# Scratch arrays, the weights' place in the queue and the first values' projection in a gated cross-attention kernel

## The chip, the cores and the metric

The kernel runs on one core of one Trainium2 chip. A core has five engines that run their own instruction lists and meet at semaphores: TensorE (PE; "PEld" is its loading of the fixed operand), VectorE (DVE), ScalarE (ACT), GpSimd (POOL) and SyncE (SP). Transfers between the chip's memory and the core are DMAs. SP and ACT issue them here, each in the order of its own list, and 16 DMA engines carry them out. The metric is the device time of the kernel in microseconds (us).

## The reference, cut to what matters

There are 8 batches of x (256 rows of 128) and of a context (512 rows of 128). Each batch goes through cross-attention with 16 heads of 8 numbers, then through a layer of 8 experts of which each row uses two.

```python
def attention(query, key, value, mask, W_Q, W_K, W_V, W_O):       # query: the normalised x
    Q, K, V = split_heads(query @ W_Q.T), split_heads(key @ W_K.T), split_heads(value @ W_V.T)
    scores = where(mask, -inf, Q @ K.T / sqrt(8))                 # 16 heads, 256 x 512
    return merge_heads(softmax(scores) @ V) @ W_O.T
def experts(x):                                                    # x: normalised again
    topk_p, topk_i = top_k(softmax(x @ Wg), 2)
    return sum(p * (relu(x @ W1[e] + b1[e]) @ W2[e] + b2[e]) for p, e in zip(topk_p, topk_i))
x = x + tanh(g_xattn) * attention(layernorm(x), ctx, ctx, ...)
x = x + tanh(g_ffn) * experts(layernorm(x))
```

The mask of the inputs is False everywhere.

## The kernel before, in words

**Pipeline.** The kernel advances in steps of 16 slots. In a step, up to five batches are at work: `p` (normalise, project q and k), `a` (maxima of the scores, values), `b` (scores, exponentials, weighted values), `c` (output projection, routing, first experts), `d` (the other experts, store). Each engine has a `step` function with the same slots; the first steps and the last are written out, the middle ones are a loop. With batch 0 as `a` the step is the second one; with batch 0 as `b`, the third; with batch 1 as `b`, the fourth.

**Stacks.** The products of q and k are made in bfloat16, with each number split into three parts (`q_parts`, `k_parts`: the leading part and two rests). Six products of parts give the score, so each head has 6 terms of 8 rows, 48 rows in all, in `q_stack` and `k_stack`, rows 0 to 47 for one head of a pair and 64 to 111 for the other. Two more rows (48, 49) of `q_stack` take the negated maximum of the scores, in two parts, against rows of ones in `k_stack`, so that `scores` gives the score less its maximum.

**How a stack is made.** PE projects (`project_q` at slot 3, `project_k` at slot 6), ACT copies the result out, POOL splits it in four operations (`split_full`; for batch 0 it is shared between ACT, DVE and POOL), and SP writes the parts to a scratch array in the chip's memory (`write_parts`, three DMAs that hold the six terms between them) and reads the terms back as rows (`read_stack`, two DMAs for each of q and k and each half of the pairs). For batch 0 ACT's queue does this for q. The scratch arrays are laid out by term, head of the pair, row of the head: a read of one head takes six blocks that lie apart, of 8 rows each.

**Maxima.** `max_scores` on PE makes the scores in turn for 8 pairs of heads and 2 tiles of rows (16 products in a batch, v = 0 to 15, at slots 4 to 15 of one step and 0 to 3 of the next), `reduce_max` on DVE takes their maxima. After v = 7 DVE negates and splits the first half's maxima, PE transposes them (`transpose_max`, slot 12), DVE copies them (`copy_maxT`, slot 13), and SP sends them through `max_scratch` into `q_stack` (`max_rows`). `scores` of the next step's slot 0 waits for that. For batch 0 the first 12 products rotate over three buffers (`ROTATED`), and `scores` of batch 0 also waits until all 12 have been reduced.

**Order on SP.** SP works through its list in order; a wait holds all that is behind it. In `step`: second stack reads of `a`; context and mask of `p`; maxima of `b`, second half; the experts' weights, in the step in which batch 0 is `b`; for batch 0 as `a` the maxima's first half; scratch writes of `p`; first stack reads of `p`; maxima of `a`, first half; store of `d`. `project_out` of batch 0 (slot 8 of the next step) waits for all weights.

**Branch.** PE reads a flag (is any mask set) and branches before the second step; the list without the mask is the one that runs.

## Time and profile before

| what | us |
|---|---|
| median of 3 runs (403.6 to 404.9) | 404.81 |
| the profiled execution, its own time | 404.38 |
| its span, first to last instruction | 402.2 |
| PE busy | 349.4 (87%) |
| DVE busy | 265.5 (66%) |
| ACT busy | 221.2 (55%) |
| POOL busy | 70.5 (18%) |

The span is 2.2 us shorter than the execution's time; the rest lies around it. Busy times are averages over unlike stretches: the first 80 us fill the pipeline and hold most of the standstill, the rest is PE at work nearly without a break. A row of the timeline gives start, duration, engine, line, operation, what it writes and reads, how many, and in square brackets the idle time of the engine ahead of it and what ended it.

### The profile page before, as it was taken

The page shows a single profiled execution, that of the slowest core. Times are in us where ns is not written, and L with a number is a line of the kernel's source. Part 1 is how long each engine was busy: PE and PEld are TensorE (multiplying, and loading weights), DVE is VectorE, ACT ScalarE, POOL GpSimd, SP SyncE. Part 2 cuts the span into 40 slices and gives each one's busy share as a digit, 9 for nine tenths or more (in the row PEclk, how much of TensorE's full clock was granted, in tenths as well). Part 3 has the DMA queues.
Part 4 walks back from the last instruction along what each step waited for, and adds up shares of the span by engine and source line. Part 5 has one row for each costly group of instructions (what it writes and reads, how often), then busy time and mean ns, then how long its engine had stood idle before and what let it go on. Part 6 is the DMA issues. An engine that isn't in the chain of part 4 may idle for free.

```text
span 402.2 us, 8619 instructions
## 1 busy us (share of the span) xinstructions
PE 349.4 (87%) x2913; PEld 198.1 (49%) x2913; DVE 265.5 (66%) x639; ACT 221.2 (55%) x474; POOL 70.5 (18%) x97
## 2 busy tenths in 40 slices
PE   3155789298999999999999999999999999999785
PEld 1012224033555556554655465555555656567675
DVE  3448848378777688768787787768677865333343
ACT  2000547267566666666656666666666666673332
POOL 4742123102312041104012401221100000000000
PEclk9999999779899999999999999999999999999999
DMA  8540539231321122312231044104200000000000
GB/s 234 162 146 11 167 111 309 88 99 42 105 81 55 41 91 79 85 41 72 85 99 41 0 138 110 43 0 127 68 19 2 2 15 4 2 13 2 0 15 13
DMA packets 28325, 28.35 MB, mean 70 GB/s; under 512 B 2488, under 2 KB 23872, under 8 KB 28032
## 3 DMA queue, kind: packets, MB, share of 16 engines
q1 hardware_dynamic: 26824, 26.90, 22.0%
q10 hardware_dynamic: 1464, 0.98, 0.8%
q8 instruction: 20, 0.33, 0.4%
q14 instruction: 17, 0.14, 0.1%
HBM read 17.25 MB, written 10.62 MB: 69 GB/s over the span
## 4 chain that ended last, share of the span: by engine, by line
PE 61%; DMA 12%; DVE 12%; issue 5%; SPq 3%; POOL 3%; ACT 2%; ACTq 1%; DVEq 0%; POOLq 0%
PE bank L665 13%; PE ffn_bank L765 12%; PE ffn_bank L747 9%; PE st_bank L643 7%; DVE row_max L989 5%; PE mx_bank L601 4%; PE mx_bank L747 4%; DMA max_scratch<-neg_maxT 3%; DMA k_scratch<-k_parts 3%; DMA ctx_sb<-in_ctxT 3%; DVE acc L1098 2%; PE st_bank L765 2%; DMA q_stack<-q_scratch 2%; PE bank L686 2%; SPq L353 2%
## 5 line engine op out<-in xcount | busy, mean ns | idle before, releaser
L867 ACT ACTIVATE probs<-st_bank 128x512 f32<-128x512 f32 x256 | 139.3, 600 | 55.9 <-PE st_bank L643 55.5
L989 DVE TENSOR_REDUCE row_max<-mx_bank 128x2 f32<-128x1024 f32 x107 | 130.7, 1222 | 55.1 <-PE mx_bank L601 55.0
L665 PE MATMUL bank<-probs,v_sb 128*32 128x256 f32 x1024 | 84.4, 402 | 0.0
L643 PE MATMUL st_bank<-q_stack,k_stack 50*128 50x256 bf16 x512 | 54.9, 283 | 12.8 <-DMA q_stack<-max_scratch 8.4
L765 PEld LDWEIGHTS ffn_bank<-w_sb,h_sb 128*128 128x128 f32 x400 | 48.4, 191 | 22.8 <-issue 14.0
L765 PE MATMUL ffn_bank<-w_sb,h_sb 128*128 128x128 f32 x400 | 57.7, 287 | 1.9 <-DVE acc L1098 1.9
L905 ACT ACTIVATE h_sb<-ffn_bank,b_sb 128x256 f32<-128x256 f32 x90 | 37.7, 470 | 30.8 <-PE ffn_bank L747 30.8
L601 PE MATMUL mx_bank<-k_stack,q_stack 48*128 48x512 bf16 x214 | 43.9, 401 | 10.8 <-DVE row_max L989 4.3
L747 PE MATMUL ffn_bank<-xn2T,w_sb 128*128 128x256 f32 x180 | 51.7, 410 | 0.0
L495 POOL TENSOR_TENSOR rstd<-var_eps,minus_half 128x2 f32<-128x2 f32 x16 | 11.2, 700 | 220.0 <-DVE var_eps L970 220.0
L747 PEld LDWEIGHTS ffn_bank<-xn2T,w_sb 128*128 128x128 f32 x180 | 31.0, 192 | 21.4 <-issue 18.9
L665 PEld LDWEIGHTS bank<-probs,v_sb 128*32 128x32 f32 x1024 | 20.4, 109 | 39.3 <-issue 39.0
L643 PEld LDWEIGHTS st_bank<-q_stack,k_stack 50*128 50x128 bf16 x512 | 15.8, 95 | 45.9 <-issue 17.5
L1098 DVE SCALAR_TENSOR_TENSOR acc<-ffn_bank,route_w,acc 128x128 f32<-128x128 f32 x100 | 30.2, 342 | 5.9 <-PE ffn_bank L765 5.0
L905 ACT ACTIVATE h_sb<-mx_bank,b_sb 128x256 f32<-128x256 f32 x38 | 15.9, 470 | 18.7 <-PE mx_bank L747 18.5
L989 DVE TENSOR_REDUCE row_max<-ffn_bank 128x2 f32<-128x1024 f32 x17 | 20.8, 1221 | 6.1 <-PE ffn_bank L601 6.1
L747 PE MATMUL mx_bank<-xn2T,w_sb 128*128 128x256 f32 x76 | 20.5, 392 | 0.5 <-ACT xn2T L882 0.5
L601 PEld LDWEIGHTS mx_bank<-k_stack,q_stack 48*128 48x128 bf16 x214 | 10.9, 96 | 19.0 <-DVE row_max L989 10.5
L1098 DVE SCALAR_TENSOR_TENSOR acc<-st_bank,route_w,acc 128x128 f32<-128x128 f32 x28 | 8.5, 346 | 10.9 <-PE st_bank L765 10.7
L747 PEld LDWEIGHTS mx_bank<-xn2T,w_sb 128*128 128x128 f32 x76 | 12.9, 190 | 5.0 <-issue 2.9
L765 PE MATMUL st_bank<-w_sb,h_sb 128*128 128x128 f32 x112 | 15.2, 278 | 0.1
L765 PEld LDWEIGHTS st_bank<-w_sb,h_sb 128*128 128x128 f32 x112 | 14.2, 191 | 1.2 <-issue 0.4
(101 smaller groups left out, 318.3 us busy)
## 6 DMA issues: line engine op xcount, KB each, us to landing
k_stack<-k_scratch SPq DMA_DIRECT2D x32, 192.0 KB
k_scratch<-k_parts SPq DMA_DIRECT2D x8, 384.0 KB, 2.5
q_stack<-q_scratch SPq DMA_DIRECT2D x28, 96.0 KB
ctx_sb<-in_ctxT SPq DMA_DIRECT2D x8, 256.0 KB, 5.9
k_scratch<-k_parts SPq DMA_DIRECT2D x8, 256.0 KB, 2.9
w_sb<-in_w SPq DMA_DIRECT2D x2, 1024.0 KB
q_scratch<-q_parts SPq DMA_DIRECT2D x7, 192.0 KB, 2.1
mask_all<-in_mask SPq DMA_DIRECT2D x2, 512.0 KB, 5.8
```

What stands on the lines that cost most here:

```text
L353: queue.dma_start(rows[p.par][64 * j:64 * j + QK_ROWS, pairs, :], scratch[p.par, :, j, :, pairs, :]).then_inc(stack_in[p.par][half], 16)
L495: gp.tensor_tensor(dst[:, :], var_eps[:, :], minus_half[:, :], ALU.pow).then_inc(ready, 1)
L601: mm = pe.matmul(target[:, j, :], q_stack[a.par][r0:r0 + QK_ROWS, i, qt * P:(qt + 1) * P], k_stack[a.par][r0:r0 + QK_ROWS, i, :], start=Tr ...
L643: mm = pe.matmul(st_bank[:, j, cc * S:(cc + 1) * S], k_stack[b.par][r0:r0 + rows, i, ch * P:(ch + 1) * P], q_stack[b.par][r0:r0 + rows, i, ...
L665: mm = pe.matmul(av_bank[VW * jj:VW * (jj + 1), (g % 2) * S:(g % 2 + 1) * S], v_sb[b.par][:, ch, 4 * g + jj, :], probs[:, g % 2, unit, jj ...
L686: mm = pe.transpose(misc[:, k * P:(k + 1) * P], att_sb[:, gl, t * P:(t + 1) * P], eye_f[:, :])
L747: mm = pe.matmul(bank_x[:, ch * S:(ch + 1) * S], w1_sb[:, x_, ch * P:(ch + 1) * P], xn2T[n.par][:, :], start=True, stop=True)
L765: mm = pe.matmul(target[:, k * P:(k + 1) * P], h_sb[:, x_ % 4, ch, t * P:(t + 1) * P], w2_sb[:, x_, ch, :], start=(ch == 0), stop=(ch == H ...
L867: act.activation(probs[:, g % 2, u % 4, j, :], st_bank[:, j, :], ACT.Exp, scale=SCALE).then_inc(probs_ready, 1)
L905: act.activation(h_sb[:, x_ % 4, ch, :], bank_x[:, ch * S:(ch + 1) * S], ACT.Relu, bias=b1_sb[:, x_, ch:ch + 1]).then_inc(h_ready, 1)
L989: dve.tensor_reduce(row_max[:, qt, :, i], source[:, :, :], AX_X, ALU.max).then_inc(mx_read, 1)
L1098: dve.scalar_tensor_tensor(out=acc[c.par][:, t, :], in0=source[:, k * P:(k + 1) * P], scalar=route_w[c.par][:, t, x_:x_ + 1], in1=acc[c.pa ...
```

## The change

Four things change.

- The scratch arrays are laid out by head of the pair, term, row of the head. A read of one head is then 48 rows at one distance. A write is cut by head: two DMAs from partitions 0 to 63, two from 64 to 127. For that `q_parts` and `k_parts` get a fourth slot with a second copy of the leading part, made by ACT for batch 0 (`second_high`) and by POOL in the other batches; the first DMA of a half takes all four slots as terms 0 to 3, the second takes two of them again as terms 4 and 5.
- SP now writes and reads q of batch 0 as well. In a step the scratch writes of `p` stand ahead of the first maxima of batch 0.
- The experts' weights are issued behind the maxima of `a` instead of ahead of the scratch writes.
- For batch 0, `project_v` and ACT's copy of it move from slot 13 to 15, and ACT instead of DVE copies the first transposed maxima, at slot 12.

The title's words "no fill products" have no counterpart in the diff.

```diff
-Q_RUNS = [(0, 3, 1), (0, 2, 1), (0, 1, 1)]
-K_RUNS = [(0, 1, 3), (1, 1, 2), (2, 1, 1)]
+Q_SLOTS = (1, 2, 0, 3)
+K_SLOTS = (0, 1, 3, 2)
+Q_PAIR = slice(1, 3)
+K_PAIR = slice(0, 2)
-SCRATCH_DMAS = len(Q_RUNS)
-SPLITS = 4
+SCRATCH_DMAS = 2 * 2
+SPLITS = 5
...
-        k_parts = sb("k_parts", [P, 3, S2], BF16)
-        q_parts = sb("q_parts", [P, 3, S], BF16)
+        k_parts = sb("k_parts", [P, 4, S2], BF16)
+        q_parts = sb("q_parts", [P, 4, S], BF16)
...
-        k_scratch = nc.dram_tensor("k_scratch", [2, TERMS, 2, DK, PAIRS, S2], BF16, kind="Internal").ap()
-        q_scratch = nc.dram_tensor("q_scratch", [2, TERMS, 2, DK, PAIRS, S], BF16, kind="Internal").ap()
+        k_scratch = nc.dram_tensor("k_scratch", [2, 2, TERMS, DK, PAIRS, S2], BF16, kind="Internal").ap()
+        q_scratch = nc.dram_tensor("q_scratch", [2, 2, TERMS, DK, PAIRS, S], BF16, kind="Internal").ap()
...
+            def write_parts(p, parts, pair, scratch, _, high, split, written):
+
+                if p.first:
+                    hold(sp, high, 2)
+                hold(sp, split, count(p, SPLITS, SPLITS))
+                if not p.early:
+                    hold(sp, stack_in[p.par][1], 16 * STACK_DMAS * p.turn)
+                half = P // 2
+                for j in range(2):
+                    rows = slice(half * j, half * (j + 1))
+                    for terms, slots in ((slice(0, 4), slice(0, 4)), (slice(4, 6), pair)):
+                        sp.dma_start(scratch[p.par, j, terms].rearrange("t d i n -> (d i) t n"), parts[rows, slots, :]
+                                     ).then_inc(written, 16)
+
+            def read_stack(p, half, _, pair, scratch, rows, high, split, written):
+
+                hold(sp, written, count(p, 16 * SCRATCH_DMAS, 16 * SCRATCH_DMAS))
+                pairs = slice(half * HALF, (half + 1) * HALF)
+                for j in range(2):
+                    sp.dma_start(rows[p.par][64 * j:64 * j + QK_ROWS, pairs, :],
+                                      scratch[p.par, j, :, :, pairs, :].rearrange("t d i n -> (t d) i n")
+                                      ).then_inc(stack_in[p.par][half], 16)
+
             def write_scratch(p):
-                if not p.first:
-                    write_parts(sp, p, *q_job)
-                write_parts(sp, p, *k_job)
+                for job in ((k_job, q_job) if p.first else (q_job, k_job)):
+                    write_parts(p, *job)
...
-                if b and b.first:
-                    for dst, src in ((wo_sb[:, :], woT), (wg_sb[:, :], wg), (w1_sb[:, :, :], w1),
-                                     (b1_sb[:, :, :], b1), (w2_sb[:, :, :, :], w2), (b2_sb[:, :], b2)):
-                        sp.dma_start(dst, src).then_inc(ffn_in, 16)
+                if p:
+                    write_scratch(p)
                 if a and a.first:
                     max_rows(a, 0)
                 if p:
-                    write_scratch(p)
                     read_stacks(p, 0)
                 if p and p.first:
                     read_stacks(p, 1)
                 if a and not a.first:
                     max_rows(a, 0)
+                if b and b.first:
+                    for dst, src in ((wo_sb[:, :], woT), (wg_sb[:, :], wg), (w1_sb[:, :, :], w1),
+                                     (b1_sb[:, :, :], b1), (w2_sb[:, :, :, :], w2), (b2_sb[:, :], b2)):
+                        sp.dma_start(dst, src).then_inc(ffn_in, 16)
...
-                gp.tensor_scalar(parts[:, 0, :], full[:, :], 1.0, 1.0, ALU.mult, ALU.mult).then_inc(split, 1)
-                hold(gp, split, count(a, SPLITS, 1))
-                gp.tensor_tensor(rest[:, :], full[:, :], parts[:, 0, :], ALU.subtract).then_inc(split, 1)
+                for slot in (slots[3], slots[0]):
+                    gp.tensor_scalar(parts[:, slot, :], full[:, :], 1.0, 1.0, ALU.mult, ALU.mult).then_inc(split, 1)
                 hold(gp, split, count(a, SPLITS, 2))
+                gp.tensor_tensor(rest[:, :], full[:, :], parts[:, slots[0], :], ALU.subtract).then_inc(split, 1)
...
-                        if a and slot == 13:
+                        if a and slot == (15 if a.first else 13):
                             project_v(a)
...
+            def second_high(parts, slots, ready):
+                act.wait_ge(ready, 1)
+                act.copy(parts[:, slots[3], :], parts[:, slots[0], :]).then_inc(ready, 1)
...
+            def copy_first_maxT():
+                act.wait_ge(neg_max_mm, 1)
+                act.copy(neg_maxT[:, :], misc[:, :].bitcast(BF16)[0:M_ROWS * 2 * HALF, 0:S]).then_inc(neg_maxT_ready, 1)
...
-            write_parts(act, Batch(0, 0), *q_job)
-            act.wait_ge(stack_ones, 1)
-            for half in range(2):
-                read_stack(act, Batch(0, 0), half, *q_job)
...
-                    if a and slot == 13:
+                    if a and not a.first and slot == 13:
                         copy_maxT(a, 0)
```

SP's list in the second step, from the maxima of batch 0 on. Before:

```order
L407 DMA max_scratch<-neg_maxT 16x256
L412 DMA q_stack0<-max_scratch 2x1024 x2
L345 DMA q_scratch<-q_parts 128x3x256
L345 DMA q_scratch<-q_parts 128x2x256
L345 DMA q_scratch<-q_parts 128x256
L345 DMA k_scratch<-k_parts 128x3x512
L345 DMA k_scratch<-k_parts 128x2x512
L345 DMA k_scratch<-k_parts 128x512
L353 DMA q_stack1<-q_scratch 48x1x1024 x2
L353 DMA k_stack1<-k_scratch 48x1x2048 x2
```

Now, from the last two of the eight scratch writes on:

```order
L375 DMA k_scratch<-k_parts 64x4x512
L375 DMA k_scratch<-k_parts 64x2x512
L405 DMA max_scratch<-neg_maxT 16x256
L410 DMA q_stack0<-max_scratch 2x1024 x2
L383 DMA q_stack1<-q_scratch 48x1024 x2
L383 DMA k_stack1<-k_scratch 48x2048 x2
```

The scratch writes of batch 1 have moved ahead of the maxima of batch 0; the reads follow these directly, and a read's shape is 48 rows without an inner piece.

SP's list in the third step, from the second half of batch 0's maxima on (`L407`, `L412`), with the six loads of the weights. Before:

```order
L407 DMA max_scratch<-neg_maxT 16x256
L412 DMA q_stack0<-max_scratch 2x1024 x2
L431 DMA wo_sb<-in_woT 128x128
L431 DMA wg_sb<-in_wg 128x8
L431 DMA w1_sb<-in_w1 128x2048
L431 DMA b1_sb<-in_b1 128x16
L431 DMA w2_sb<-in_w2 128x2048
L431 DMA b2_sb<-in_b2 8x128
L345 DMA q_scratch<-q_parts 128x3x256
```

Now, later in the same step, from the first stack reads of batch 2 on:

```order
L383 DMA q_stack0<-q_scratch 48x1024 x2
L383 DMA k_stack0<-k_scratch 48x2048 x2
L405 DMA max_scratch<-neg_maxT 16x256
L410 DMA q_stack1<-max_scratch 2x1024 x2
L439 DMA wo_sb<-in_woT 128x128
L439 DMA wg_sb<-in_wg 128x8
L439 DMA w1_sb<-in_w1 128x2048
L439 DMA b1_sb<-in_b1 128x16
L439 DMA w2_sb<-in_w2 128x2048
L439 DMA b2_sb<-in_b2 8x128
```

The weights have moved behind the scratch writes, the stack reads and the maxima's first half of the step.

PE's list without the mask at the end of the second step (`L601` the maxima's products, `L574` `project_v`, `L643` `scores`):

```order
 L622 MATMUL bank7<-eye_b,neg_max_parts 16x128 x2
 L601 MATMUL mx_bank<-k_stack0,q_stack0 128x512 x2
-L574 MATMUL bank7<-wv_sb,ctx_sb0 128x128 x4
 L601 MATMUL ffn_bank<-k_stack0,q_stack0 128x512 x2
 L601 MATMUL st_bank<-k_stack0,q_stack0 128x512 x2
+L574 MATMUL bank7<-wv_sb,ctx_sb0 128x128 x4
 L643 MATMUL st_bank<-q_stack0,k_stack0 128x256 x4
```

`project_v` of batch 0 has moved behind the last two of the twelve leading products.

## Rows read from the trace of the kernel before

**Rows 1.** The page: clock granted to PE in 40 slices, and the chain by engine.

```profile
PEclk9999999779899999999999999999999999999999
...
PE 61%; DMA 12%; DVE 12%; issue 5%; SPq 3%; POOL 3%; ACT 2%; ACTq 1%; DVEq 0%; POOLq 0%
```

**Rows 2.** The chain that ended last, in order of time: start, duration, what.

```profile
25.78 9.16 DVE row_max L989 x8
...
36.95 3.21 DMA max_scratch<-neg_maxT
...
74.12 4.58 DMA max_scratch<-neg_maxT
...
274.19 2.71 DMA k_scratch<-k_parts
...
278.70 5.46 DMA max_scratch<-neg_maxT
```

**Rows 3.** PE's waits: for whom, us in total, times, longest.

```profile
PE st_bank L643 <- DMA q_stack<-max_scratch: 8.4, 3, 7.9
...
PE mx_bank L601 <- DMA q_stack<-q_scratch: 4.2, 1, 4.2
...
PE mx_bank L601 <- DMA k_stack<-k_scratch: 1.6, 1, 1.6
```

**Rows 4.** Timeline, 260 to 292 us: a late k write, a late first product.

```profile
273.26 1.56 SPq L345 DMA_DIRECT2D k_scratch<-k_parts  x3
...
286.00 0.39 PE L643 MATMUL st_bank<-q_stack,k_stack 50*128 50x256 bf16 x4 [0.39 <-DMA q_stack<-max_scratch]
```

**Rows 5.** Timeline, 0 to 26 us: batch 0's k write, PE's first products after the branch.

```profile
10.30 1.57 SPq L345 DMA_DIRECT2D k_scratch<-k_parts  x3
...
17.66 0.66 PE L543 MATMUL bank<-eye_f,xn 128*128 128x128 f32 x2 [5.80 <-issue]
...
19.72 1.22 PE L552 MATMUL bank<-xnT,wq_sb 128*128 128x256 f32 x2 [1.41 <-ACT xnT L841]
...
25.13 0.61 PE L601 MATMUL mx_bank<-k_stack,q_stack 48*128 48x512 bf16 x2 [4.18 <-DMA q_stack<-q_scratch]
```

**Rows 6.** Timeline, 23 to 43 us: POOL's splits for batch 1, DVE, the first scores.

```profile
23.50 0.67 POOL L490 TENSOR_TENSOR q_parts<-q_rest,q_parts 128x256 bf16<-128x256 f32 x1
...
29.43 0.62 POOL L484 TENSOR_SCALAR k_parts<-k_full 128x512 bf16<-128x512 f32 x1 [5.27 <-ACT k_full L850]
...
32.27 1.15 POOL L490 TENSOR_TENSOR k_parts<-k_rest,k_parts 128x512 bf16<-128x512 f32 x1
...
39.65 1.23 DVE L989 TENSOR_REDUCE row_max<-ffn_bank 128x2 f32<-128x1024 f32 x1 [1.64 <-PE ffn_bank L601]
...
42.15 0.61 PE L643 MATMUL st_bank<-q_stack,k_stack 50*128 50x256 bf16 x4 [2.11 <-DVE row_max L989]
```

**Rows 7.** Timeline, 50 to 100 us: batch 2's k, scores of batch 1, the output projection.

```profile
58.08 1.12 PE L567 MATMUL bank<-ctx_sb,wk_sb 128*128 128x512 f32 x2 [0.24 <-DMA ctx_sb<-in_ctxT]
...
64.54 1.76 SPq L345 DMA_DIRECT2D k_scratch<-k_parts  x3
...
80.66 0.61 PE L643 MATMUL st_bank<-q_stack,k_stack 50*128 50x256 bf16 x4 [7.87 <-DMA q_stack<-max_scratch]
...
97.01 0.71 PE L702 MATMUL bank<-wo_sb,att_nT 128*128 128x128 f32 x4
```

**Rows 8.** Stretches: length, busy times, granted clock, share of 16 DMA engines, GB/s.

```profile
13.00:14.00 1.00, 0.00 (x0) 0.00 (x0) 0.26 (x3) 0.00 (x0) 0.56 (x1) 1.00 1.00 311
23.00:24.00 1.00, 0.00 (x0) 0.00 (x0) 0.00 (x0) 0.00 (x0) 0.85 (x2) 1.00 0.38 145
78.00:80.00 2.00, 0.00 (x0) 0.00 (x0) 0.00 (x0) 0.00 (x0) 0.00 (x0) 0.50 0.02 3
```

**Rows 9.** DMAs of one tile: k's reads (issue in ns), the maxima's (landing, us).

```profile
L353 SPq DMA_DIRECT2D k_stack<-k_scratch x32: 690/693/916, 14.1 to 288.2; - x32
...
DMA to landing us min/median/max: 1.3/2.6/5.5
```

74 lines of the change are left out of this document (29 added, 45 removed).

## The prediction

> **What bounds the kernel now.** I read the page first. Its chain gives TensorE (PE) 61% of the span, and the clock line shows PE at full clock but for two dips before 110 us [rows 1]. So most of the span is PE's own stream, eight batches deep in a pipeline, and only places where PE stands still can give time back. The chain in order of time shows them: up to 80.66 us it runs over the DMA steps (stack reads, scratch writes, the round trip of the maxima) and VectorE, and after that only once more, at 274 to 286 us [rows 2]. PE's waits agree: 4.2 us for `q_stack`, 1.6 for `k_stack`, 8.4 for the maxima's rows, nearly all of it one wait of 7.9 [rows 3]. From 86 us on PE waits for a transfer only 0.39 us, at 286.00 [rows 4]. The question is therefore how much earlier `scores` of batch 1 can start than 80.66 us.
>
> Four stretches lead there. (a) Batch 0: SP's queue writes k from 10.30 and reads it, ScalarE's does both for q, and the first maxima start at 25.13 [rows 5]. (b) Twelve maxima, paced by VectorE at 1.145 us each (9.16 for 8), one round trip of the maxima, `scores` of batch 0 at 42.15 [rows 2, 6]. (c) Up to `project_k` of batch 2 at 58.08. (d) From there over the split of k, its write, its reads and the maxima to 80.66 [rows 7].
>
> **Why the stack reads are slow.** While the scratch writes run, the 16 DMA engines are busy with a share of 1.00 at 311 GB/s; while the stack reads run alone it is 0.38 at 145 GB/s [rows 8]. 0.38 of 16 is six engines, and the source of a read has six terms as its outermost rows, each a block of its own. Turned, a read is 48 equal rows on both sides. I take it that it then runs on all 16, up to 2.7 times as fast. The Trainium skill (DMA: Bandwidth & Descriptors, "Why a DMA increments its semaphore by 16 and not by 1") has the count of engines as the largest number up to 16 that divides the outermost sizes of both sides: six now, 16 after; the trace agrees on the six.
>
> **The writes are cut in halves.** Each write is now four DMAs from 64 partitions in place of three from 128. No row shows such a write. Its bounds are 330 GB/s, as the 128-partition writes now (311 in [rows 8]; k's 768 KB land 3.64 us after the first issue, 273.26 to 276.90 [rows 2, 4], that is 1.3 us until data flow and 2.35 of data), and 145, the nearest row with fewer partitions (48). I take the middle, 235: k's data take 3.35 us and land 4.65 after the first issue, 1.0 later than now. The Trainium skill (SBUF — State Buffer, "Can I just issue two DMAs to hit both halves?") speaks against this edit: two transfers to the two halves of the partitions hardly run faster together than one, and its table has 64 partitions at 196 GB/s where 128 reach 328. No run here shows that; by it k's data take an estimated 4.0 us, and the sum below would end at about 392.5.
>
> **The sum, part by part.**
>
> (a) SP now writes q behind k. k's four issues of 0.5 us (three take 1.57 now) from 10.30, as today, end at 12.35, q's at 14.2; 1.18 MB at 235 GB/s from 11.1 are through by 16.1 and land by 16.8. k's half is read meanwhile, q's first half issued by 18.2 and landed near 20.0 (1.8 of flight, between 1.3 [rows 9] and 2.7 [rows 2]). ScalarE, rid of its seven DMAs, copies `xnT` as soon as PE has transposed (17.66 + 0.66), in 0.4 us, so `project_q` (19.72 now, 1.22 long [rows 5]) starts at 18.75 and ends at 20.0, and the maxima, behind it on PE, can't start sooner. That was 25.13. Start 20.0, range 19.7 to 21.5; **gain 5.1**. The copies of the first term (`second_high`, some 0.4 to 0.6 us on ScalarE) lie in its idle time ahead of `project_q`; if that cover were gone, they would cost those 0.6 us.
>
> (b) `write_scratch` of batch 1 now stands ahead of the first maxima on SP. So the maxima's write waits for k's split. GpSimd ends q's split at 24.17 [rows 6], 24.6 with its new copy, then has k (ScalarE hands it over by 24.3, today's 29.43 less 5.1) in 3.99 us (29.43 to 33.42 [rows 6]) plus the new copy of 0.62, as the one at 29.43, and a gap: 29.35. SP issues four writes until 31.4. The maxima are ready then too: their write goes out 11.8 us after the first product today (25.13 to 36.95), and some 0.4 less when the copy, now on ScalarE, doesn't stand behind VectorE's next reduction. The row write goes out at 31.4 with k's data in flight until 34.0, and lands at 34.6 (3.2 us, as today's 3.21 [rows 2]). Reading it back takes 1.9 (landed at 78.70 [rows 2], PE at 80.66 [rows 7]), so `scores` can start at 36.5 (range 35 to 38). VectorE is through by 35.4 (42.15 less 5.1 and 1.64): with `project_v` behind the last leading product its wait of 1.64 us goes [rows 6]. From 42.15: **gain 5.65**, 0.55 of it new. `project_v` itself hides under the last three reductions (3.4 us).
>
> (c) Batch 1's scratch is then long written; its reads follow the row read at once (four issues of 0.69 [rows 9], some 3 us of flight) and land near 41. PE takes seven slots from 42.15 to 58.08, 2.0 us each without its waits, and wants the reads after four, at 44.5. The wait of 1.6 us goes, and 0.24 for `ctx` at 58.08 [rows 3, 7]. PE is slow here, whatever the clock line says: four products of `scores` take 0.61 us at 42.15, as at 80.66 where the clock row reads 0.50, and 0.39 at 286.00 [rows 4, 6 to 8]. One stall fewer may bring the fast state forward; I count 0.4 (0 to 1.5). `project_k` at 36.5 + 15.93 - 1.87 - 0.4 = 50.2: **2.2 more**.
>
> (d) From `project_k`: SP gets the split 6.45 us after it now (64.54 [rows 7]), 7.1 with the extra copy (0.62 to 0.77); k lands 4.65 later; two reads are issued in 1.4 (0.69 each [rows 9]; less if 48 rows issue faster); the maxima's row write lands 2.2 later and is read in 1.85: 17.2. Now it is 22.58, since the weights (2.1 MB) lie ahead of k's write and slow reads ahead of the maxima's write: 4.58 us there [rows 2], 1.3 at the least elsewhere [rows 9]; 2.2 is between these, nearer the lower since 384 KB of reads on 16 engines are still ahead of it. PE alone would be ready at 72.79 (80.66 less 7.87), 14.7 after `project_k`, so 2.5 us of the wait stay. `scores` of batch 1 start at 67.4: **5.4 more**, 13.3 in all.
>
> The weights follow at 66, land by about 75 and are wanted by `project_out`, 16.35 us after the step's start (97.01 now): at 83.7. Behind them in the queue lie batch 2's second reads and `ctx` of batch 3 (landed by 78); `project_k` wants that two slots sooner, at 6/8 of 16.35, 79.7 by this estimate. Cover 1.7 us; if it is gone, each us of lateness is a us of time.
>
> Afterwards: the clock row had fallen to 0.50, its lower level of 1.2 GHz, after the long wait (78 to 80 [rows 8]); with one of 2.5 us it may or may not. Its lower level costs 0.22 per four products (0.61 against 0.39) and as much again in the rest of a slot, over some two slots: 0.6 (0 to 1). In each later step the chain of (d) ends within 0.4 us of PE's need; at 286.00 PE waits 0.39 [rows 4], before the others it doesn't. It gets 0.65 (copy) and 1.0 (write) longer and about 3 shorter, as the row write lies behind reads on 16 engines and no more 5.46 us [rows 2]. So 0.4 is gained at 286, nothing lost. Together 13.3 + 0.6 + 0.4 = **14.3 us**. Span 402.2 - 14.3 = 387.9; the profiled run took 404.38, so 2.2 around the span: 390.1; the median lies 0.4 above that run: **390.5**. The words on fill products have no line in the diff and cost nothing.
>
> **Rivals.**
> 1. Halves at half rate: a DMA on half of the partitions reaches half of 330, 165, reads included. (a) 22.0, (b) 39.3, `project_k` 53.4, chain 19.2: 72.6. Gain 8.1 + 0.6: 396. For it: the page above points this way, at less price. Against: six engines now carry 145 into 48 partitions, 24 each, so it is the engines that limit.
> 2. The reads don't spread (six engines still), writes as assumed: the start is 0.7 later only, since the first half's reads now go first, but (d) has 4.6 in place of 2.2, and each of five later chains ends 1.65 later with, as I read PE's missing waits, no more than 0.4 to spare, 6.2 us: 400. Against it: the share of 0.38.
> 3. **Slower:** both at once. Then each later chain (batches 3 to 7) is 0.65 + 2.4 later, 2.75 of it in PE's way after that spare, five times 13.8 us, against a front gain of 6.1 + 0.6: 412. It decides from a lateness of 1.6 us per chain.
> 4. Full rate of 330: 389, inside my range.
>
> **How the numbers follow.** Forecast with rival 4: 0.74, range 386 to 394. Rival 1: 0.12. Rival 2: 0.06. Rival 3: 0.04. An unseen loss that eats nearly all (a dip of the clock, late `ctx`): 0.04, half of it within 0.3%. 0.3% is about what a measurement of this kernel can tell from no change. So faster 0.94, same 0.02, slower 0.04. The range goes from 385.5 (start 35 in (b), a faster (d), no second dip of the clock) to 397, which takes in rival 1.
>
> **What would show it.** DMA share near 1 in the stack reads (wrong: 0.38); first maxima near 20; `scores` of batch 0 near 36 and of batch 1 near 67, with no wait over 3 us there; k's write landing about 4.6 us after its first issue; no wait of PE for the maxima's rows after 100 us. The forecast is wrong if the write's landing passes 6 us, if PE's branch (its first product of the second batch at 17.66) moves, or if `project_out` waits for the weights.

## The result, and the profile after

The changed kernel takes 400.84 us (median of 11 runs, 397.59 to 402.91) against 405.35 (11 runs, 402.53 to 409.06): a ratio of 0.988, 95% interval 0.984 to 0.992. It is faster, as forecast, but by 4.5 us and not by 14.3, and 400.84 lies above the range. The profiled execution took 397.59 (span 395.4), the shortest of the eleven; that of before lay 1.0 under its median. So the traces differ by 6.8 us, the medians by 4.5.

The page of after: the granted clock in 40 slices, and the chain by engine.

```profile
PEclk9995599895899999999999999999999999999999
...
PE 69%; DVE 9%; DMA 8%; issue 5%; SPq 4%; POOL 3%; ACT 2%; DVEq 0%; ACTq 0%; POOLq 0%
```

PE's part of the chain rose from 61% to 69% [rows 1]; there is a second stretch of low clock near 95 us. PE's waits of after (us in total, times, longest), which answer to [rows 3]:

```profile
PE st_bank L643 <- DMA q_stack<-max_scratch: 6.5, 2, 3.6
...
PE mx_bank L601 <- DMA q_stack<-q_scratch: 2.5, 1, 2.5
```

The wait for `k_stack` is gone, the one for `q_stack` is shorter, and the 7.9 us have become 2.96 at `scores` of batch 1; the longest wait for the maxima's rows, 3.58, is now at `scores` of batch 0. The timeline of after, PE alone, has the starts that the forecast named (start, duration, engine, line, what, idle time before and its releaser):

```profile
18.70 1.22 PE L552 MATMUL bank<-xnT,wq_sb 128*128 128x256 f32 x2 [0.46 <-ACT xnT L841]
...
22.39 0.61 PE L601 MATMUL mx_bank<-k_stack,q_stack 48*128 48x512 bf16 x2 [2.47 <-DMA q_stack<-q_scratch]
...
40.23 0.61 PE L643 MATMUL st_bank<-q_stack,k_stack 50*128 50x256 bf16 x4 [3.58 <-DMA q_stack<-max_scratch]
...
52.45 1.13 PE L567 MATMUL bank<-ctx_sb,wk_sb 128*128 128x512 f32 x2
...
70.13 0.60 PE L643 MATMUL st_bank<-q_stack,k_stack 50*128 50x256 bf16 x4 [2.96 <-DMA q_stack<-max_scratch]
...
86.45 0.71 PE L702 MATMUL bank<-wo_sb,att_nT 128*128 128x128 f32 x4
```

First maxima 22.39 (25.13 before, 20.0 forecast), `scores` of batch 0 at 40.23 (42.15, 36.5), `project_k` of batch 2 at 52.45 (58.08, 50.2), `scores` of batch 1 at 70.13 (80.66, 67.4) [rows 5 to 7]. At that point 10.5 us are gained, and `project_out` of batch 0 still has them: 97.01 became 86.45. Only 6.8 arrive at the end.

Where they go is seen by one event that each batch has once, on VectorE: the add that closes a batch's attention (`x_all<-bank`). The table gives its lead, that is how much earlier than before (97.76, 139.41, 181.47, 224.59, 266.65, 307.54, 346.60, 375.07 us) it starts, in us, for eight kernels; below zero is later. Each lead is from one profiled execution. Batches 1 to 4 fall in steps with GpSimd's splits. The last columns are all runs' medians and ratios to before, with the 95% interval.

| kernel | batch 0 | 1 | 2 | 3 | 4 | 5 | 6 | 7 | median | ratio |
|---|---|---|---|---|---|---|---|---|---|---|
| after | 10.6 | 8.4 | 7.8 | 7.3 | 6.7 | 6.6 | 6.6 | 6.8 | 400.84 | 0.988 (0.984 to 0.992) |
| e1 copies last | 9.1 | 7.2 | 7.2 | 7.2 | 7.2 | 7.6 | 7.6 | 7.8 | 397.92 | 0.979 (0.973 to 0.985) |
| e2 before, extra copy | -2.0 | -2.3 | -2.9 | -3.5 | -4.1 | -4.2 | -4.2 | -4.2 | 408.98 | 1.009 (1.006 to 1.012) |
| e3 order alone | 7.1 | 7.4 | 7.3 | 7.4 | 7.4 | 7.8 | 7.8 | 8.0 | 396.95 | 0.981 (0.976 to 0.987) |
| e4 arrays alone | 3.9 | 1.2 | 0.7 | 0.1 | -0.5 | -0.6 | -0.6 | -0.6 | 404.09 | 0.998 (0.995 to 1.001) |
| e7 max write early | 11.4 | 12.7 | 12.6 | 12.4 | 12.4 | 12.9 | 12.9 | 13.1 | 392.55 | 0.969 (0.966 to 0.973) |
| e13 after, max write early | 11.3 | 9.0 | 8.4 | 7.6 | 7.0 | 6.9 | 6.9 | 7.1 | 395.77 | 0.976 (0.971 to 0.982) |
| e14 max rows first, front | 12.7 | 13.1 | 13.1 | 12.9 | 12.9 | 13.4 | 13.4 | 13.6 | 391.44 | 0.965 (0.960 to 0.971) |

After loses 2.2 us between batches 0 and 1, and then 0.5 to 0.6 in each of four steps (6.7 at batch 4, 6.2 at 282.50, the end of that step; the 0.4 forecast for 286 us then comes). Those are two different things. A caution for single executions: in the ten kernels with turned arrays and q on SP all is alike up to the first maxima, and these start between 22.39 and 23.93. A difference under some 1.5 us at the front is no effect by itself; what happens within a step, and the medians, carry the argument.

### The profile page after: what moved, and what is told of

Read it like the earlier page. It is cut to its first block, busy times and chain, and to the rows that moved or that the text cites. A ratio compares the mean times of both kernels' runs of the same rounds, so it can differ in the third digit from the quotient of the medians.

```text
span 395.4 us, 8651 instructions
## 1 busy us (share of the span) xinstructions
PE 351.3 (89%) x2913; PEld 200.4 (51%) x2913; DVE 267.7 (68%) x638; ACT 222.6 (56%) x477; POOL 77.0 (19%) x111
## 4 chain that ended last, share of the span: by engine, by line
PE 69%; DVE 9%; DMA 8%; issue 5%; SPq 4%; POOL 3%; ACT 2%; DVEq 0%; ACTq 0%; POOLq 0%
PE bank L665 14%; PE ffn_bank L765 12%; PE ffn_bank L747 10%; PE st_bank L643 8%; PE mx_bank L601 5%; PE mx_bank L747 5%; DMA ctx_sb<-in_ctxT 3%; PE st_bank L765 3%; SPq L375 2%; DVE row_max L998 2%; DVE acc L1107 2%; PE bank L567 2%; DVE xn L986 2%; DMA max_scratch<-neg_maxT 2%; PE bank L686 2%
## 5 line engine op out<-in xcount | busy, mean ns | idle before, releaser
L643 PE MATMUL st_bank<-q_stack,k_stack 50*128 50x256 bf16 x512 | 55.5, 284 | 8.5 <-DMA q_stack<-max_scratch 6.5
L601 PE MATMUL mx_bank<-k_stack,q_stack 48*128 48x512 bf16 x214 | 43.9, 399 | 8.7 <-DVE row_max L998 6.2
L643 PEld LDWEIGHTS st_bank<-q_stack,k_stack 50*128 50x128 bf16 x512 | 15.8, 95 | 40.8 <-issue 22.4
L747 PE MATMUL mx_bank<-xn2T,w_sb 128*128 128x256 f32 x76 | 21.3, 404 | 0.5 <-ACT xn2T L886 0.5
L601 PEld LDWEIGHTS mx_bank<-k_stack,q_stack 48*128 48x128 bf16 x214 | 11.1, 97 | 16.2 <-DVE row_max L998 11.5
L986 DVE TENSOR_SCALAR xn<-x_all,ln_mv,rstd 128x128 f32<-128x128 f32 (+1 forms) x32 | 15.2, 562 | 1.8 <-POOL rstd L495 1.8
L765 PE MATMUL st_bank<-w_sb,h_sb 128*128 128x128 f32 x112 | 16.0, 289 | 0.1
```

The lines of the kernel that those rows point to most:

```text
L601: mm = pe.matmul(target[:, j, :], q_stack[a.par][r0:r0 + QK_ROWS, i, qt * P:(qt + 1) * P], k_stack[a.par][r0:r0 + QK_ROWS, i, :], start=Tr ...
L643: mm = pe.matmul(st_bank[:, j, cc * S:(cc + 1) * S], k_stack[b.par][r0:r0 + rows, i, ch * P:(ch + 1) * P], q_stack[b.par][r0:r0 + rows, i, ...
L747: mm = pe.matmul(bank_x[:, ch * S:(ch + 1) * S], w1_sb[:, x_, ch * P:(ch + 1) * P], xn2T[n.par][:, :], start=True, stop=True)
L765: mm = pe.matmul(target[:, k * P:(k + 1) * P], h_sb[:, x_ % 4, ch, t * P:(t + 1) * P], w2_sb[:, x_, ch, :], start=(ch == 0), stop=(ch == H ...
L986: ln = dve.tensor_scalar(dst[:, t, :], x_all[:, bass.ds(2 * n.n + t, 1), :].rearrange("p t d -> p (t d)"), ln_mv[:, t, 0:1], rstd[:, t:t + ...
```

## Experiments: the loss in the loop

In the loop the engine beside GpSimd is VectorE, which normalises for the experts (`xn`). Timelines of GpSimd and VectorE in the same step of four kernels; before first:

```profile
184.69 1.16 POOL L486 TENSOR_TENSOR k_rest<-k_full,k_parts 128x512 f32<-128x512 f32 x1
185.34 0.85 DVE L977 TENSOR_SCALAR xn<-x_all,ln_mv,rstd 128x128 f32 x2
```

After:

```profile
177.47 1.16 POOL L486 TENSOR_TENSOR k_rest<-k_full,k_parts 128x512 f32<-128x512 f32 x1
177.53 1.43 DVE L986 TENSOR_SCALAR xn<-x_all,ln_mv,rstd 128x128 f32 x2
```

The second copy of 0.62 us moved GpSimd's subtraction back, into the stretch in which VectorE has its two `xn`; these took 1.43 us and not 0.85. The single `xn` show how (view by tile, shortest, median and longest in ns; before, then after):

```profile
L977 DVE TENSOR_SCALAR xn<-x_all,ln_mv,rstd x2: 335/466/596, 185.3 to 185.9; 128x128 f32 x2
L986 DVE TENSOR_SCALAR xn<-x_all,ln_mv,rstd x2: 333/754/1175, 177.5 to 178.6; 128x128 f32 x2
```

In both kernels the second `xn` takes a plain 0.33 us and starts when the subtraction ends (185.85 and 178.63); the first lasts until then. So what counts is when the subtraction ends. VectorE's next reduction stands behind the two `xn`, and PE waits for it in after:

```profile
180.15 0.39 PE L601 MATMUL mx_bank<-k_stack,q_stack 48*128 48x512 bf16 x2 [0.38 <-DVE row_max L998]
```

Two runs test it, one from each side.

**e1**: the second copy behind the rests, from the bf16 part.

```diff
-    for slot in (slots[3], slots[0]):
-        gp.tensor_scalar(parts[:, slot, :], full[:, :], ...)
+    gp.tensor_scalar(parts[:, slots[0], :], full[:, :], ...)
...
+    gp.tensor_scalar(parts[:, slots[3], :], parts[:, slots[0], :], ...)
```

> The changed kernel, with GpSimd's second copy of a leading part behind the rests instead of ahead of them. Theory (the extra copy pushes GpSimd's 1.16 us subtraction k_rest into the stretch in which VectorE normalises for the experts, and the two engines hinder each other there): the two xn of that place take 0.85 us again and not 1.43, some 0.57 us is saved in each of four steps, and the time is 2.3 us under the changed kernel's 400.8, near 398.5, a ratio to the kernel before of 0.983. Rival (what was given back in the loop comes from the writes and reads being later or slower, which the order of the copies leaves as it is): xn may be short again, but the time stays at 400.8, ratio 0.988.

**e2**: the kernel before, with that copy and nothing else.

```diff
-    gp.tensor_scalar(parts[:, 0, :], full[:, :], ...)
+    for slot in (3, 0):
+        gp.tensor_scalar(parts[:, slot, :], full[:, :], ...)
```

> The kernel before, with only one thing added: GpSimd makes each later leading part twice, the second into a slot that nothing reads. Theory (the copy hinders VectorE by where it moves the subtraction): xn of the experts' normalisation goes from 0.85 to 1.43 us in four steps and the time rises by about 2.3 us, ratio 1.006; the writes start 0.6 us later in each step, which nothing waits for. Rival (GpSimd's copy is free): ratio 1.000, and the loss in the loop of the changed kernel has another cause.

The same rows of e1:

```profile
177.47 1.16 POOL L485 TENSOR_TENSOR k_rest<-k_full,k_parts 128x512 f32<-128x512 f32 x1
178.12 0.85 DVE L986 TENSOR_SCALAR xn<-x_all,ln_mv,rstd 128x128 f32 x2
```

And of e2:

```profile
188.17 1.16 POOL L487 TENSOR_TENSOR k_rest<-k_full,k_parts 128x512 f32<-128x512 f32 x1
188.24 1.44 DVE L978 TENSOR_SCALAR xn<-x_all,ln_mv,rstd 128x128 f32 x2
```

In e1 the lead stays at 7.2 from batch 1 to batch 4, and the median is 2.9 under that of after (2.3 expected; the intervals just touch). Below, e7 and e13 differ by the same edit, and by 3.2. The profiled execution of e1 ends 0.6 later than that of after all the same: it is 1.0 ahead at the add of batch 7, and then PE is at its lower clock for longer (0.50 from 372 to 376 us, 0.70 to 380; in after 0.75 and 0.83). In e2 the lead falls by 0.6 in each step (-2.3 to -4.1 over three), like that of after, and the median is 3.2 over before's 405.78 of that comparison; its first 2.0 us arise ahead of the loop, 0.8 of them already at PE's first product (18.47 against 17.66). The cause of the loss in the four steps is shown from both sides: it is the place of the copy, not its length, since e1 has the copy too. The Trainium skill has the rule (SBUF — State Buffer, "Who interferes with whom"): VectorE and GpSimd share a pair of ports, and in some forms the instruction that issues second stands until the other is done. The trace agrees: in each of the four kernels the first `xn` ends within 0.1 us of `k_rest`, whether it had begun 0.06 or 0.65 us behind it.

## Experiments: arrays, order and the step of batch 2

**e3**: the old arrays and writes with the new order on SyncE (SP), the later weights and the first values behind. **e4**: the new arrays, writes and copies with the old order; batch 0's q stays on SP.

```diff
 e3 (in the kernel before; e4 is the reverse in the changed one)
-    if b and b.first:
-        weights
-    if a and a.first:
-        max_rows(a, 0)
     if p:
         write_scratch(p)
+    if a and a.first:
+        max_rows(a, 0)
+    if p:
         read_stacks(p, 0)
...
+    if b and b.first:
+        weights
```

> The kernel before with the changed order alone: the scratch writes of a step ahead of the first max rows, expert weights later, first values behind the leading maxima with ScalarE's copy of the first max rows. Arrays and writes as before, so reads still run on six engines. Theory (most of the gain at the front is the arrays'): first leading maxima still at 25.1 us, scores of batch 0 near 42, scores of batch 1 at 77 to 79 against 80.7 before and 70.1 in the changed kernel, time 402 to 404, ratio 0.995. Rival (the order brings most of it): scores of batch 1 at 73 or earlier, ratio 0.990 or less.

> The changed kernel with the order of the kernel before: first max rows ahead of the scratch writes, weights and first values where they were, VectorE's copy of the first max rows; the turned arrays, the halved writes and the doubled copies stay. Theory (most of the gain at the front is the arrays'): first leading maxima at 22.4 us as in the changed kernel, scores of batch 0 at 38 to 40, scores of batch 1 at 71 to 74, ratio 0.990. Rival (the order brings most of it): scores of batch 1 at 77 or later, ratio 0.998 or more, since the loss in the loop stays.

My theory fell. `scores` of batch 1 start at 72.84 in e3 (80.66 before, 70.13 after) and at 76.67 in e4: the order alone brings 7.8 us, the arrays alone 4.0. At the end e3's median is 3.9 us under that of the whole change (their intervals just overlap), and e4 is no different from before. The arrays' 2.5 us at batch 1 (e1 70.37, e3 72.84) are lost by the end of batch 1's attention: 7.2 in e1, 7.4 in e3. (e4 keeps the copies' place, so its lead falls in the loop as that of after does.)

What takes them shows in e1, in the step in which batch 1 is attended and batch 2's maxima are made. The timeline of e1, SP, VectorE and PE:

```profile
95.83 2.69 SPq L375 DMA_DIRECT2D k_scratch<-k_parts  x4
98.66 0.26 DVE L1018 COPY neg_maxT<-bank 16x256 bf16<-16x256 bf16 x1
98.67 1.55 SPq L383 DMA_DIRECT2D q_stack<-q_scratch  x2
101.22 0.77 SPq L383 DMA_DIRECT2D k_stack<-k_scratch  x2
102.14 0.32 SPq L405 DMA_DIRECT2D max_scratch<-neg_maxT  x1
105.55 0.53 SPq L410 DMA_DIRECT2D q_stack<-max_scratch  x2
...
107.41 0.39 PE L643 MATMUL st_bank<-q_stack,k_stack 50*128 50x256 bf16 x4 [1.77 <-DMA q_stack<-max_scratch]
```

The maxima are copied by 98.92, but their write goes out at 102.14: SP stands in front of k's reads until k's write, of four issues and half-tile transfers, has landed (101.2), and the maxima's write is queued behind those reads. PE then waits 1.77 us. **e7** moves one line: the maxima's write ahead of k's reads (its own reads stay behind them), on top of e1.

```diff
     for n, job in enumerate((q_job, k_job)):
+        if n and between:
+            max_write(between, 0)
         read_stack(p, half, *job)
...
-    max_rows(a, 0)
+    max_read(a, 0)
```

> The kernel with the copies last, and from the second batch on the leading max write issued ahead of the k reads (its rows are read behind them as before). Theory (the gain of the arrays is given back in the step of batch 2, since the max rows are held behind the wait for the k writes: the copy that they come from ends at 98.9 us, the write is issued at 102.1, and the scores of batch 2 wait 1.77 us for them): scores of batch 1 at 68 to 69 us and not 70.4, no wait of the scores of batch 2, time 2 to 3.5 us under the 397.9 of the copies last. Rival (the granted clock or another wait takes it): the wait goes but the span shrinks by under 1 us.

The same stretch of e7:

```profile
96.39 0.26 DVE L1029 COPY neg_maxT<-bank 16x256 bf16<-16x256 bf16 x1
96.40 1.55 SPq L383 DMA_DIRECT2D q_stack<-q_scratch  x2
98.10 0.31 SPq L407 DMA_DIRECT2D max_scratch<-neg_maxT  x1
98.99 0.77 SPq L383 DMA_DIRECT2D k_stack<-k_scratch  x2
100.10 0.52 SPq L415 DMA_DIRECT2D q_stack<-max_scratch  x2
...
103.59 0.40 PE L654 MATMUL st_bank<-q_stack,k_stack 50*128 50x256 bf16 x4 [0.22 <-DMA q_stack<-max_scratch]
```

The wait is 0.22, `scores` of batch 1 start at 69.28 (I had said 68 to 69), the lead rises to 12.7 and keeps to 12.4 or more: 392.55, 5.4 under e1, more than the 3.5 expected. PE's starts in the two traces, taken one by one, show where the 5.4 lie. 1.1 come at `scores` of batch 1, which wait 1.71 and not 2.85 us, 1.2 more by 81 us, 1.55 from the shorter wait at batch 2, and 1.6 right behind it. The second and the last of these, about half, fall in stretches behind the waits, in which PE is at its lower clock for longer in e1 than in e7. From e1, 75 to 77 us and behind the wait that ends at 107.41; then the like from e7, the same time and behind the wait that ends at 103.59:

```profile
75.00:77.00 2.00, 2.00 (x15) 0.69 (x12) 1.23 (x1) 1.10 (x3) 0.00 (x0) 0.50 1.05 428
109.00:111.00 2.00, 2.00 (x14) 1.52 (x12) 0.84 (x3) 0.00 (x0) 0.00 (x0) 0.50 1.00 223
```

```profile
75.00:77.00 2.00, 2.00 (x20) 0.98 (x20) 1.74 (x5) 1.08 (x3) 0.00 (x0) 1.00 1.07 231
105.00:107.00 2.00, 2.00 (x23) 1.14 (x21) 1.53 (x4) 0.96 (x3) 0.29 (x1) 1.00 0.76 178
```

So in these two traces 2.7 us of spared waits are worth 5.4, and 2.3 of the 5.4 lie still at the front.

**e13** puts the same line into the changed kernel itself, the copies as the change has them.

> The changed kernel itself (both leading copies ahead of the rests, as in the change), with the later leading max writes ahead of the k reads and nothing else. Theory (two losses that add: 0.57 us in each of four steps from the copies' place, and the step of batch 2 from the max rows' place): xn of the experts again 1.43 us, 2.3 us slower than with the copies last, 394.5 to 395.5, and the gain at the scores of batch 1 still there at the end of the step of batch 2 where PE's clock stays up. Rival (the slow stretch of PE's clock in that step, 90 to 101 us in the changed kernel's profile, was a cause of its own and not what hid the max rows): the stretch and its 2.2 us are back, 397 or more.

395.77: 5.1 under after, 3.2 over e7. By the medians the two losses add: after 400.84, without the copies' place 397.92, without the max rows' place 395.77, without both 392.55. The profiled execution of e13, though, shows what the rival said: 2.4 us lost in that step (11.3 to 9.0) with no wait for the max rows. PE is at its lower clock there, so by its trace alone the line brought nothing in that step; that it brings 5.1 rests on the medians, whose intervals don't overlap. One stretch of after and the same of e13, then of e1 (columns as in [rows 8]):

```profile
93.00:95.00 2.00, 2.00 (x11) 1.13 (x4) 1.58 (x4) 1.03 (x2) 1.16 (x1) 0.50 0.00 0
```

```profile
93.00:95.00 2.00, 2.00 (x6) 1.64 (x7) 0.78 (x4) 0.59 (x1) 0.44 (x1) 0.50 0.09 21
```

```profile
93.00:95.00 2.00, 1.87 (x16) 1.07 (x15) 1.48 (x3) 1.79 (x4) 1.69 (x3) 1.00 0.00 0
```

In after the clock is at 1.2 GHz from 91 to about 101 us, in e13 from 90 to 100, in e1 it stays at 2.4 there and falls at about 108, behind its wait. In each of the three, PE had been busy about half of the two us just ahead. In after the slow stretch lay over the hold of the max rows, so its trace shows no wait for them; in e1 the wait shows. What makes the stretch ten us long in the three kernels with turned arrays and early copies (after, e4, e13), and none to four at that place in the others (but for e12, with its own long wait there), I can't settle from one profiled execution each.

**e8**: e1 with the weights in their old place.

```diff
+    if b and b.first:
+        weights
     if p:
         write_scratch(p)
```

> The kernel with the copies last, and the expert weights loaded in their old place, ahead of the scratch writes of the third batch. Theory (1.9 MB of weights hold the DMA engines for some 5 us just ahead of the max rows): scores of batch 1 at 73.5 to 76 us and not 70.4, time up by 3 to 5 us over the 397.9 of the copies last. Rival (the later weights only hide what the next wait takes): scores of batch 1 later by under 1.5 us, the time by under 1 us.

The rival was right on the time: 397.75 (ratio 0.982, 0.979 to 0.985) against 397.92. `scores` of batch 1 start 2.0 later, but 1.2 of it is there at `project_k` of batch 2, ahead of which the weights can't have acted (their first issue is at 53.35). From `project_k` to `scores` it takes 18.40 (53.99 to 72.39) where e1 takes 17.56 (52.81 to 70.37), 0.8 more, and that is gone by batch 1's end (lead 8.0 against 7.2). On top of the other changes the later weights bring nothing that these runs can tell. In the kernel before they go out later, at 59.19, since the second half of batch 0's maxima ahead of them takes until 58.60, and so nearer to k's write: there k takes 8.0 us from its first issue to its landing, here 6.2, in after 5.3.

## Experiments: the front

**e6**: e1 with batch 0's q on ScalarE's queue, as before.

```diff
-    for job in ((k_job, q_job) if p.first else (q_job, k_job)):
-        write_parts(p, *job)
+    for job in ((k_job,) if p.first else (q_job, k_job)):
+        write_parts(sp, p, *job)
...
+    write_parts(act, Batch(0, 0), *q_job)
```

> The kernel with the copies last, and batch 0's q written and read through ScalarE's queue, as before the change. Theory (the first leading maxima were 2.4 us later than forecast because eight issues of 0.7 to 0.9 us stand in one queue ahead of the first read): first read of k issued near 14.5 us and not 16.4, first leading maxima at 20.5 to 21.2 and not 22.4. Rival (the DMA engines' rate decides: half the rows of a tile go at some 215 GB/s, and 1.2 MB is written ahead of the reads): the reads are issued earlier, but land as before, leading maxima at 22.0 or later.

PE in e6, timeline:

```profile
21.40 1.22 PE L553 MATMUL bank<-xnT,wq_sb 128*128 128x256 f32 x2 [2.92 <-ACT xnT L842]
...
24.36 0.61 PE L602 MATMUL mx_bank<-k_stack,q_stack 48*128 48x512 bf16 x2 [1.73 <-DMA q_stack<-q_scratch]
```

The first maxima are 2 us later, not earlier: at 22.0 or later, as the rival said, but the reads are not issued earlier, as both said. ScalarE issues four writes (4.00 us) and then q's reads ahead of its `xnT` copy, so `project_q` starts 2.7 later; k's first reads go out at 17.43, not 16.43, as k's write lands later with q's beside it; and PE waits last for q's read, which now runs beside all four of k's. The median is 398.68 (0.985, 0.981 to 0.989). So a second queue doesn't make this front faster. The eight issues end 1.3 us sooner (15.03, not 16.31), and q's write lands no sooner (17.9 in both). The rates of after (windows as in [rows 8]): a stretch in which the half-tile writes run alone, and one with batch 0's reads alone.

```profile
61.00:62.00 1.00, 1.00 (x14) 0.39 (x12) 0.93 (x4) 1.00 (x3) 0.00 (x0) 1.00 0.96 207
18.00:19.00 1.00, 0.54 (x3) 0.30 (x2) 0.00 (x0) 0.37 (x1) 0.94 (x3) 1.00 1.02 270
```

Writes from 64 partitions fill the engines (0.96) and move 207 GB/s where 128 moved 311; reads now run at a share of 1.02 and 270 GB/s, not 0.38 and 145 [rows 8].

**e5**: e1 with batch 0's first max rows through ScalarE's queue, right behind its copy of them, and not behind k's four writes on SP.

```diff
-    if a and a.first:
-        max_rows(a, 0)             # SP
...
         copy_first_maxT()
+        max_rows(act, a, 0)        # ScalarE
```

> The kernel with the copies last, and the first max rows (batch 0, leading half) written and read through ScalarE's queue, so that they no longer stand behind four writes of k on SyncE's queue. Theory (what was missing of the gain at the scores of batch 0 is the max write's place behind the k writes, whose landing took 4.28 us there and 1.3 us in the kernel with the order alone): landing 1.3 to 2.5 us, scores of batch 0 at 37.8 to 38.8 us and not 40.4, scores of batch 1 some 1.5 us earlier as well. Rival (the k writes hold the 16 engines, whichever queue the small write is in): landing 3.5 us or more and scores of batch 0 at 39.7 or later.

The same write in the chain of after and in that of e5:

```profile
34.11 4.28 DMA max_scratch<-neg_maxT
```

```profile
34.07 2.71 DMA max_scratch<-neg_maxT
```

It lands in 2.7 us and not 4.3, between theory and rival, and `scores` of batch 0 start at 38.83 (40.37 in e1); counted from the first maxima that is 16.1 us against 18.0. In e3, where k's three full-width writes had been issued 1.4 us ahead, the same write is back after 1.4 us (36.74 to 38.15), and e3, with first maxima 3 us later than after (25.41), has `scores` of batch 0 at 40.42, 0.2 us behind it. The median is 393.89 (0.971, 0.966 to 0.976), 4.0 under e1; the lead from batch 1 on is 9.5 against 7.2, that is 2.3 more, and only 1.5 of it is this place. The rest I leave open.

## Experiments: what the arrays are worth, and faster versions

**e9** is e5 and e7 together; **e10** is e3 with e7's line; **e11** is e5 with the whole leading max rows (write, wait, read) between scratch writes and stack reads in every step; **e12** the same on the arrays, writes and single copy of before.

```diff
 e11 (e12 makes the same order in the kernel before)
     if p:
         write_scratch(p)
-    if a and a.first:
-        max_rows(a, 0)
+    if a and not a.first:
+        max_rows(sp, a, 0)
     if p:
         read_stacks(p, 0)
...
-    if a and not a.first:
-        max_rows(a, 0)
```

> The copies last, the first max rows through ScalarE's queue and the later leading max writes ahead of the k reads, together. Theory (the max rows' path to the scores is what the loss hung on, and its two places lie one behind the other): scores of batch 0 at 38.8 us and of batch 1 near 67.7, no wait of the scores of batch 2 over 0.3 us; 391 to 392, that is 1 to 1.5 us under the 392.55 of the early max write alone. Rival (the second place takes the first one's gain, as it did with the weights): 392.5 as before.

> The kernel before's arrays and full-width writes (reads on six engines) with the changed order and the later max writes ahead of the k reads; only one leading copy on GpSimd. Tells what the turned arrays are worth once the max rows are not held up. Theory (the arrays bring the front what their runs showed, 2.5 us at the scores of batch 1): 394.5 to 396 against 392.55 with the arrays turned. Rival (the arrays bring nothing behind the front, since full-width writes of 1.57 us in three issues and the shorter copies make up for the slower reads): 392 to 393.5.

> The copies last, the first max rows through ScalarE's queue, and in every later step the whole of the leading max rows (write, wait, read) between the scratch writes and the stack reads, so that the row read is not queued behind the k reads either. Theory (the max rows are what the scores wait for, the stack reads have several us to spare): scores of batch 1 at 66.5 to 67.7 us, 390 to 391.5. Rival (the stack reads now wait for the max rows in each step of the loop and the leading maxima wait for them): a new wait of the leading maxima for k_stack or q_stack in the loop, 393 or more.

> The same order of the max rows (first through ScalarE's queue, later ones whole ahead of the stack reads) with the arrays, the full-width writes and the single leading copy of the kernel before. Theory (the turned arrays are worth 2 to 3 us at the front): 392.5 to 394.5, 2 to 3 us over the kernel with turned arrays beside it. Rival (the arrays are worth nothing or less once the order is right): within 1 us of it or below.

e9 391.85, ratio 0.967 (0.961 to 0.972); e10 395.48, 0.973 (0.965 to 0.981); e11 391.93, 0.965 (0.960 to 0.970); e12 403.10, 0.994 (0.990 to 0.997). In e9 `scores` of batch 0 start at 40.62, not at the 38.8 expected, as its first maxima are 1.2 later than those of e5. The partner of e10 is e7, which has the same order and the turned arrays: with the max rows unheld these are worth 2.9 us by the medians (392.55, 395.48; the intervals overlap, so it is not shown), where with the rows held they were worth nothing (e1, e3). The chains show what they change. Of e10 at 68 us, where the maxima's row read is queued behind k's reads on six engines:

```profile
68.57 4.71 DMA q_stack<-max_scratch
```

Of e7, on sixteen:

```profile
66.45 2.78 DMA q_stack<-max_scratch
```

e12, the order of e11 on the old arrays, missed its 392.5 to 394.5 by almost nine us, and there the arrays are worth 11: batch 0 waits 4.8 us for its max rows, and in the step after the weights `project_k` waits 4.61 us for `ctx`, queued behind them (timeline of e12, PE):

```profile
91.61 2.07 PE L573 MATMUL bank<-ctx_sb,wk_sb 128*128 128x512 f32 x2 [4.61 <-DMA ctx_sb<-in_ctxT]
```

e11 has the largest lead of all, 14.4 us at batch 2 by the measure of the table, and loses 2.9 of it before batch 3. The timeline of e11, VectorE, at the turn of the loop:

```profile
188.60 0.49 DVE L979 BATCH_NORM_STATS2 ln_stats<-x_all 128x6 f32 x2 [3.55 <-issue]
```

In e9 the row at that place says 2.15, in before 1.93, in e12, which has e11's order, 3.87. From 193 to 196 us PE is at its lower clock in e11 (0.52), at 1.00 in e9. **e14** keeps e11's order for batches 1 and 2 and has e7's in the loop.

> Copies last, first max rows through ScalarE's queue, the leading max rows whole ahead of the stack reads for batches 1 and 2 alone, and in the loop only their write ahead of the k reads. In the kernel with the whole rows ahead everywhere, 14.4 us were gained by 165 us and 2.9 of them lost at 185 to 197 us, where VectorE waited 3.55 us for its instructions at the loop's turn with the stack reads holding the DMA engines. Theory (the stack reads that the max rows push to the loop's turn delay the fetch): the gain of 14 us stays to the end, 388.5 to 390.5. Rival (the fetch is that late whatever stands in front, or a slow stretch of PE's clock comes elsewhere): 391.5 to 392.5 as in the three kernels beside it.

The row says 2.13 in e14, the lead keeps to 12.9, and the span is 388.6; but the median is 391.44, over what I expected (388.5 to 390.5) and not to be told from e9, e11 and e7. That the order makes the row long is shown (e11, e12, e14); that it costs time in the median is not. That group, at 0.965 to 0.969, is over 3% faster than before and some 2% faster than after.

## Why the prediction was wrong, point by point

The forecast gain was 14.3 us, the profiled execution shows 6.8. Of the 7.5 that are missing, 2.8 are at `scores` of batch 1 (10.5 gained, not 13.3), 2.2 go in the step of batch 2, 2.2 by the copies, and the 0.6 that the clock was to give back did not come; at the end 0.2 more is gained. In the medians the gain is a further 2.3 smaller.

- **The bound was read rightly.** What could be gained lay ahead of `scores` of batch 1: after gains 10.5 us there, e7 11.4, e14 14.1. The reads run on all sixteen engines (share 1.02), so rival 2 is out, and that the time is near its 400 is chance; no chain of the loop became PE's limit, so rival 3 is out. The half-tile writes' 207 GB/s lie between rival 1's 165 and my 235, and the reads were not at half rate.
- **(a) forecast 5.1, measured 2.7.** `project_q` ended at 19.92 as said (20.0). The term that failed is the flight of q's first read, taken as 1.8 us. The chain of after:

```profile
18.27 4.07 DMA q_stack<-q_scratch
```

  It runs with k's reads on full engines, behind writes slower than assumed; the issues were 0.69 (k) and 0.89 (q), not 0.5. The range's end, 21.5, was passed by 0.9.
- **(b) forecast 5.65, measured 1.9.** GpSimd's split ended at 31.27, not 29.35 (1.9 late, as PE's maxima and `project_k` were 2.4 late); four issues took 2.76 until the row write, not 2.05; the row write landed in 4.28, not 3.2. Sum 3.7. e5 shows that 1.6 of the landing is its place behind k's writes.
- **(c) was 1.5 better** than forecast: 12.22 from `scores` to `project_k`, not 13.7, with PE's slow stretch ending sooner.
- **(d) forecast 17.2, measured 17.68**, wait left 2.96 (2.5 forecast). The chain of after has k's landing and the row write:

```profile
61.18 3.24 DMA k_scratch<-k_parts
...
65.36 2.91 DMA max_scratch<-neg_maxT
```

  k landed 5.3 us after its first issue (59.13) and not 4.65. Of the 4.9 us by which (d) is shorter than before, 2.7 are k's landing (8.0 before) and 1.7 the row write (4.58 before). The weights, given as the first reason, were worth 0.8 us where a run moved them alone (e8), but there they went out 7 us ahead of k's write, before 5. How much of the 2.7 is theirs in the kernel before no run shows.
- **"0.4 is gained at 286, nothing lost" is the step that failed most.** I followed the chain of (d) into the loop and found nothing late; I did not ask which engine runs beside GpSimd's new copies. That cost 0.57 in each of four steps, 2.9 to 3.2 us in the medians (e1, e2, e13 against e7). And I took it that a chain which ends within 0.4 us of PE's need in the late steps does so in the step of batch 2 as well. There the front's gain brings PE earlier to the same SP queue, whose order holds the max rows. Moving their write by one line brings 5.1 to 5.4 us in the medians (e13, e7). By the traces of e1 and e7, 2.3 of these lie in (d) and just behind it, and 3.1 in the step of batch 2. I had weighed the queue in (b) and (d), not in the step behind. And the 0.6 that the clock was to give back is gone again by the add of batch 0; the trace of after loses its 2.2 in the step of batch 2 in a stretch at the lower clock that the sum did not have.
- **The median.** I added 0.4 to the profiled run; that of after lies 3.25 under its median. What its slower runs lost more is not known, as only this one was profiled.

With both losses out (e7) the kernel takes 392.55, inside the range and 2 us over the forecast. That is partly luck, since e7's line also makes the front faster than the change does. The front was sized at 13.3 us and brought 10.5, and the way behind it was not looked at. A loss that eats nearly all of the gain had been given a chance of 0.04; one of half the gain had none of its own.

## What to carry to other kernels

When a front is made faster, follow the gain step by step to the end: in each later step ask which queue, in its program order, makes a ready transfer wait for one that is not. A small transfer on which an engine waits goes ahead of the large ones, even by one line; count with the wait also the low clock that can follow it. And a copy added to an idle engine is priced by what it pushes into whose way, not by its length.

## What the runs showed of the hardware

- A 128x128 `xn` on VectorE that starts during GpSimd's 128x512 subtraction (1.16 us) ends within 0.1 us of it: 1.18 us long when the subtraction began 0.06 ahead (after), 0.60 when it began 0.65 ahead (before, e1), and 0.34 without one.
- PE's four products of `scores` take 0.61 us where the granted clock reads 0.50 (40.23 in after) and 0.39 or 0.40 where it reads 1.00 (103.59 in e7); but 0.61 also at 42.15 in before, where it reads 1.00. Behind the waits of 2.85 and 1.77 us in e1 the reading is 0.50 for several us; it is so for a shorter time behind the 1.71 of e7, and not at all behind its 0.22.
- Sixteen engines moved 207 GB/s from 64 partitions (share 0.96) and 311 from 128 (share 1.00). The Trainium skill's table (SBUF — State Buffer, "Door 1: The DMA port swizzle") gives 196 and 328. The trace agrees within some 6%, and 207 is nearer to 196 than to the 235 that I took from the middle of my bounds.
- At the loop's turn VectorE stands for 1.90 to 2.15 us without any releaser in fourteen kernels, and 3.55 and 3.87 in the two in which the whole max rows stand ahead of the stack reads in the loop (e11, e12). That the reads delay the loading of its instructions fits, but was not tried by itself.
